# A GNN layer whose h is transposed by the TensorE, against one whose h is accumulated transposed in PSUM on top of a copied x

## The chip, the cores and the metric

The kernel runs on one core of one Trainium2 chip. The metric is the device time of one execution in microseconds (us); a profiled execution also gives a span, which is the time between its first and last recorded instruction. A nanosecond is ns.

## What is computed

```
agg = jax.ops.segment_sum(x[src], dst, num_segments=N_NODES)
h = x + agg
h = jax.nn.relu(h @ W1 + b1)
h = h @ W2 + b2
...
x = _layernorm(x + relu(h), axis=-1)
```

x is 50000 x 512 in fp32, W1 and W2 are 512 x 512, and there are 25000 edges, sorted by dst. The dst values are 50000 times the square of a uniform number, so they crowd at small node numbers: the first 512 nodes receive 2559 edges, and from the middle on 512 nodes receive between 108 and 203.

## The kernel before

**Tiling.** Nodes are worked on in 98 groups of 512 (4 tiles of 128 nodes; the last group has 3 tiles of 112). Groups run in one loop on every engine, and the code of `body(g, ...)` on each engine works on group g's two matrix products while it prepares h of group g+1. The order of instructions on each engine is that in which `body` is written out; semaphores tie the engines together.

**Gathering.** Edges are read in windows of 128 consecutive edges that start at the granule of 32 edges in which a tile's first edge lies. Before, each tile of 128 nodes has a `first` window: SyncE (SP) loads its 128 (src, dst) pairs, VectorE (DVE) works out local node numbers and row indices, GpSimd (POOL) issues an indirect DMA that fetches only the rows of x whose edges fall in the tile, ScalarE (ACT) rounds them into a high part in fp32r, POOL subtracts to get the low part, and DVE builds a 128 x 128 one-hot matrix. TensorE (PE) multiplies: the one-hot is the stationary operand, the 512-wide gathered rows are the moving one, and high and low part make two matmuls (L873, L875) into a bank `ps_agg`. DVE adds x and writes h in SBUF (L651). Where a tile has more edges than one window holds, all four tiles go through `extra` rounds (windows, matmuls and additions into h, L679). Counted from the sorted dst, there are 9, 2 and then ten times 1 such rounds in groups 0 to 11, 21 in all, and none from group 12 on.

**Transposes.** PE transposes h in 16 matmuls of 128 columns each per group (L899), into `ps_T`; ACT copies each bank to `hT_hi` (L470) and DVE takes the rest to `hT_lo` (L718).

**Products.** Each product of a 128 x 128 weight block is three matmuls (hi x hi, hi x lo, lo x hi; L861 to L863, 512 columns wide). The first product makes 48 matmuls per group, in four blocks m = 0 to 3 of 12. The second makes 48 as well, in four tiles t = 0 to 3 of 12. ACT applies the bias b1 and the ReLU twice (L477, L481), to get the hidden value and its high part. DVE adds b2 to the second product's bank into `pre` (L733), then takes the ReLU and adds x (L741), takes statistics (L748), and POOL, ACT and a DMA finish the group.

**Between the products.** PE's `body` holds, in this order: the first product (m = 0 to 3), the front two `first` windows of group g+1, tile 0, the back two windows, tile 1, half an extra round if there is one, tile 2, the rest of the extra rounds, half of the transposes, tile 3, the other half of the transposes.

Of the kernel before, what the change touches and what calls it, by code (L numbers as in the profile page):

```python
# [13 lines left out]
P = 128  # L22
TILES = 4
FRONT, BACK = (0, 1), (2, 3)
GRAN = 32
PER_WINDOW = P // GRAN
RING = 4
NO_NODE = 65536.0
FAR = float(1 << 20)
# [4 lines left out]
PIECE = 2048  # L34

# [14 lines left out]
class Windows:  # L50

    def __init__(self, name, ahead, width, sb, sem, gath_hi, gath_lo):
        self.ahead = ahead
        self.rec = sb(name + "_rec", [P, TILES, 2], I32)
        self.rec_low = sb(name + "_rec_low", [P, TILES])
        self.local = sb(name + "_local", [P, TILES])
        self.outside = sb(name + "_outside", [P, TILES])  # L60
        self.far = sb(name + "_far", [P, TILES])
        self.row_idx = sb(name + "_row_idx", [P, TILES], I32)
        self.gath = sb(name + "_gath", [P, TILES, width])
        self.gath_hi, self.gath_lo = gath_hi, gath_lo
        self.onehot = sb(name + "_onehot", [P, TILES, P], F32R)
        self.rec_loaded = sem(name + "_rec_loaded")
        self.idx_step = sem(name + "_idx_step")
        self.idx_ready = sem(name + "_idx_ready")
        self.gathered = [sem(f"{name}_gathered_{j}") for j in range(TILES)]
        self.hi_ready = sem(name + "_hi_ready")  # L70
        self.lo_ready = sem(name + "_lo_ready")
        self.onehot_ready = sem(name + "_onehot_ready")
        self.agg_done = sem(name + "_agg_done")
        self.added = sem(name + "_added")

    def round_before(self, n, j):

        return (n if self.ahead else n - 1) * TILES + j + 1


def gnn_layer(nc, x, edges, W1, b1, W2, b2, tile_low, consts, edge_no, in_piece, out):
# [6 lines left out]
    FULL, TAIL = (P, TILES), (tail_rows, tail_tiles)  # L88
    last_granule = n_gran_all - PER_WINDOW
# [4 lines left out]
    with ctx:  # L94
# [6 lines left out]
        def sem(name):  # L101
# [3 lines left out]
        const = sb("const", [P, (3 + 2 * TILES) * P])  # L105
        ident, before, node_no = (const[:, i * P:(i + 1) * P] for i in range(3))
        low_row = const[:, 3 * P:(3 + TILES) * P]
        high_row = const[:, (3 + TILES) * P:]
# [14 lines left out]
        n_gran = sb("n_gran", [1, TILES * P], I32)  # L123
        n_round = sb("n_round", [1, TILES * P], I32)
        most_rounds = sb("most_rounds", [1, P], I32)
        n_extra = sb("n_extra", [1, P])
        n_extra_col = sb("n_extra_col", [P, 1])
        extra_row = sb("extra_row", [1, P], I32)
        start_row = sb("start_row", [1, TILES * P], I32)
# [6 lines left out]
        first = Windows("first", 0, D, sb, sem, sb("gath_hi", [P, TILES, D], F32R),  # L136
                        sb("gath_lo", [P, TILES, D], F32R))
        extra = Windows("extra", 1, D, sb, sem, sb("extra_gath_hi", [P, TILES, D], F32R),
                        sb("extra_gath_lo", [P, TILES, D], F32R))
# [4 lines left out]
        h = sb("h", [P, TILES, D])  # L144
        hT_hi = sb("hT_hi", [P, K, TILES * P], F32R)
        hT_lo = sb("hT_lo", [P, K, TILES * P], F32R)
        hid = sb("hid", [P, 2, TILES * P])
        hid_hi = sb("hid_hi", [P, K, TILES * P], F32R)
        hid_lo = sb("hid_lo", [P, K, TILES * P], F32R)
        pre = sb("pre", [P, 2, D])  # L150
# [8 lines left out]
        ps_g1 = [ps(f"ps_g1_{i}") for i in range(2)]  # L159
        ps_g2 = [ps(f"ps_g2_{i}") for i in range(2)]  # L160
        ps_agg = [ps(f"ps_agg_{i}") for i in range(2)]
        ps_T = [ps(f"ps_T_{i}") for i in range(2)]

        behind = [t[:, k, :] for t in (hT_hi, hT_lo, hid_hi, hid_lo) for k in range(K)]
        assert 2 * GC <= len(behind)
# [3 lines left out]
        piece_no = h[:, :, :].rearrange("p a d -> p (a d)")[:, 0:PIECE]  # L169
        earlier = extra.gath[:, :, :].rearrange("p a d -> p (a d)")[:, 0:PIECE]  # L170

# [27 lines left out]
        w_ready = sem("w_ready")  # L199
        setup_step = sem("setup_step")  # L200
# [3 lines left out]
        T_done = sem("T_done")  # L204
# [4 lines left out]
        hid_lo_ready = sem("hid_lo_ready")  # L209
        g2_done = sem("g2_done")  # L210
        g2_read = sem("g2_read")
        res_step = sem("res_step")
        norm_step = sem("norm_step")
        norm_ready = sem("norm_ready")
        factor_step = sem("factor_step")
# [7 lines left out]
        def extra_rounds(eng, g):  # L223

            return extras_before(eng, g), extras_before(eng, g + 1)

        def extras_before(eng, g):
            return eng.value_load(extra_row[0:1, bass.ds(g, 1)], min_val=0, max_val=1 << 20)

        def for_groups(eng, body):  # L230


            body(0, FULL, FULL, first_group=True)
            body(1, FULL, FULL)
            if full > 3:
                with eng.Fori(2, full - 1) as g:
                    body(g, FULL, FULL)
            body(full - 1, FULL, TAIL if tail_tiles else None)
            if tail_tiles:
                body(full, TAIL, None)  # L240
# [7 lines left out]

        def if_unsorted(eng):

            eng.wait_ge(order_known, 1)
            return eng.If(eng.value_load(unsorted[0:1, 0:1], min_val=0, max_val=n_sort) > 0)

# [4 lines left out]
        def _(sp):  # L258
# [43 lines left out]
            def load_record(w, g, skipped, last_used):  # L302

                starts = []
                for j in range(TILES):


                    start = sp.value_load(start_row[0:1, bass.ds(g + P * j, 1)], min_val=0, max_val=last_granule)
                    if skipped is not None:
                        start = (start + skipped * PER_WINDOW).with_bounds(min_val=0, max_val=last_granule)  # L310
                    starts.append(start * GRAN)
                if last_used is not None:
                    sp.wait_ge(w.idx_ready, last_used)
                for j in range(TILES):
                    sp.dma_start(w.rec[:, j, :], by_dst[bass.ds(starts[j], P), :]).then_inc(w.rec_loaded, 16)  # L315
                sp.dma_start(w.rec_low[:, :], tile_low[bass.ds(g, 1), :].partition_broadcast(P)
                             ).then_inc(w.rec_loaded, 16)

            def load_group(g, shape, slot_used):

                load_x(g, shape, slot_used)
                if isinstance(g, int) and g == 0:
                    sp.wait_ge(table_ready, 1)
                    load_record(first, 0, None, None)
                    sp.wait_ge(table_ready, 2)
                    load_extra(0)
                load_record(first, g + 1, None, g + 1)
                if not (isinstance(g, int) and g == 0):
                    load_extra(g)

            def load_extra(g):
                e0, e1 = extra_rounds(sp, g)
                with sp.If(e1 > e0):
                    with sp.Fori(e0, e1) as e:
                        load_record(extra, g, e - e0 + 1, e + extra.ahead)

            for g in range(min(RING, full)):
                load_group(g, FULL, False)
            if full > RING:
                with sp.Fori(RING, full) as g:  # L340
                    load_group(g, FULL, True)
            if tail_tiles:
                load_group(full, TAIL, full >= RING)
# [3 lines left out]
        def _(pool):  # L347
            nc.gpsimd.memset(minus_half[:, :], -0.5).then_inc(zeroed, 1)
            nc.gpsimd.memset(ones[:, :], 1.0).then_inc(zeroed, 1)
            nc.gpsimd.memset(first.gath[:, :, :], 0.0).then_inc(zeroed, 1)  # L350
            nc.gpsimd.memset(extra.gath[:, :, :], 0.0).then_inc(zeroed, 1)
            pool.wait_ge(zeroed, 4)
# [23 lines left out]
            def gather(w, n, again=True):  # L376
                pool.wait_ge(w.idx_ready, n + 1 + w.ahead)
                for j in range(TILES):
                    if again:
                        wait_alone(pool, w.lo_ready, w.round_before(n, j))  # L380
                    nc.gpsimd.indirect_dma_start(  # L381
                        out=w.gath[:, j, :], out_offset=None, in_=x,
                        in_offset=bass.IndirectOffsetOnAxis(ap=w.row_idx[:, j:j + 1], axis=0),
                        bounds_check=last_row, oob_is_err=False).then_inc(w.gathered[j], 16)

            def split_gathered(w, n):
                for j in range(TILES):
                    pool.wait_ge(w.hi_ready, (n + w.ahead) * TILES + j + 1)
                    pool.wait_ge(w.agg_done, w.round_before(n, j))
                    nc.gpsimd.tensor_tensor(w.gath_lo[:, j, :], w.gath[:, j, :],  # L390
                                            w.gath_hi[:, j, :].bitcast(F32),
                                            ALU.subtract).then_inc(w.lo_ready, 1)
# [604 lines left out]
```

## Time and profile before

| | before |
|---|---|
| median of 3 runs | 2760.41 us (2758.89 to 2760.47) |
| the profiled execution, time | 2759.89 us |
| the profiled execution, span | 2757.9 us |
| PE busy | 2631.4 us, 95% |
| DVE busy | 1980.8 us, 72% |
| ACT busy | 1225.9 us, 44% |
| POOL busy | 1404.1 us, 51% |
| granted TensorE clock, mean | 0.974 of full speed |
| DMA moved | 261.21 MB |

Durations of matmuls in the profile overlap, since they are pipelined: the distance from one start to the next is what one costs, and a duration is not. The same holds for weight loads (PEld), which run beside matmuls.

### The profile page before, as it was taken

The page shows a single profiled execution, that of the slowest core. Times are in us where ns is not written, and L with a number is a line of the kernel's source. Part 1 is how long each engine was busy: PE and PEld are TensorE (multiplying, and loading weights), DVE is VectorE, ACT ScalarE, POOL GpSimd, SP SyncE. Part 2 cuts the span into 40 slices and gives each one's busy share as a digit, 9 for nine tenths or more (in the row PEclk, how much of TensorE's full clock was granted, in tenths as well). Part 3 has the DMA queues.
Part 4 walks back from the last instruction along what each step waited for, and adds up shares of the span by engine and source line. Part 5 has one row for each costly group of instructions (what it writes and reads, how often), then busy time and mean ns, then how long its engine had stood idle before and what let it go on. Part 6 is the DMA issues. An engine that isn't in the chain of part 4 may idle for free.

```text
span 2757.9 us, 54364 instructions
## 1 busy us (share of the span) xinstructions
PE 2631.4 (95%) x11932; PEld 2122.5 (77%) x11933; DVE 1980.8 (72%) x3951; ACT 1225.9 (44%) x2047; POOL 1404.1 (51%) x1603
## 2 busy tenths in 40 slices
PE   3479999999999999999999999999999999999998
PEld 2257777888888888888888888888888888888886
DVE  6668777777777777777777777777777777777775
ACT  2234454444444445444444444444454444444443
POOL 3447777445445455454454454454554554544543
PEclk6589999999999999999999999999999999999999
DMA  4224223232332332332322322323323223223221
GB/s 132 54 72 139 94 91 110 92 120 93 102 114 79 108 109 77 110 95 86 108 92 85 107 87 92 106 78 97 104 72 104 94 79 104 89 85 104 86 80 59
DMA packets 231366, 261.21 MB, mean 95 GB/s; under 512 B 117345, under 2 KB 117345, under 8 KB 231328
## 3 DMA queue, kind: packets, MB, share of 16 engines
q1 hardware_dynamic: 141696, 107.18, 13.2%
q10 hardware_dynamic: 51568, 102.41, 9.9%
q0 software_dynamic: 38080, 51.39, 6.7%
q14 instruction: 16, 0.13, 0.0%
q8 instruction: 6, 0.10, 0.0%
HBM read 231.92 MB, written 102.86 MB: 121 GB/s over the span
## 4 chain that ended last, share of the span: by engine, by line
PE 92%; issue 2%; DVE 2%; DMA 1%; POOL 1%; DVEq 0%; SPq 0%; POOLq 0%; ACT 0%; ACTq 0%
PE ps_g L861 26%; PE ps_g L862 26%; PE ps_g L863 26%; PE ps_T L899 6%; PE ps_agg L873 4%; PE ps_agg L875 4%; DMA extra_gath<-in_x,extra_row_idx 1%; POOL extra_gath L381 1%; DVE h L679 0%; DVE extra_gath_lo L666 0%; PE ps_g L846 0%; DMA following<-in_edges 0%; DVE first_onehot L631 0%; DMA first_gath<-in_x,first_row_idx 0%; SPq L315 0%
## 5 line engine op out<-in xcount | busy, mean ns | idle before, releaser
L470 ACT CAST hT_hi<-ps_T 128x512 fp32r<-128x512 f32 x392 | 210.8, 589 | 951.5 <-PE ps_T L899 951.5
L861 PE MATMUL ps_g<-w_hi,hid_hi 128*128 128x512 f32 x1564 | 629.4, 402 | 2.6 <-DVE hid_lo L724 2.6
L861 PE MATMUL ps_g<-hT_hi,w_hi 128*128 128x512 f32 x1568 | 629.0, 401 | 0.0
L862 PE MATMUL ps_g<-w_lo,hid_hi 128*128 128x512 f32 x1564 | 621.7, 397 | 0.0
L863 PE MATMUL ps_g<-hT_hi,w_lo 128*128 128x512 f32 x1568 | 621.1, 396 | 0.0
L862 PE MATMUL ps_g<-hT_lo,w_hi 128*128 128x512 f32 x1568 | 620.8, 396 | 0.0
L863 PE MATMUL ps_g<-w_hi,hid_lo 128*128 128x512 f32 x1564 | 616.8, 394 | 0.0
L724 DVE TENSOR_TENSOR hid_lo<-hid,hid_hi 128x512 fp32r<-128x512 f32 x392 | 375.6, 958 | 317.8 <-ACT hid_hi L481 280.2
L407 POOL TENSOR_TENSOR inv_std<-var_eps,minus_half 128x4 f32<-128x4 f32 x98 | 105.2, 1074 | 964.4 <-DVE var_eps L760 964.2
L390 POOL TENSOR_TENSOR gath_lo<-first_gath,gath_hi 128x512 fp32r<-128x512 f32 x388 | 575.6, 1514 | 3.9 <-ACT gath_hi L456 3.9
L381 POOL DMA_INDIRECT first_gath<-in_x,first_row_idx x392 | 407.8, 1040 | 133.8 <-issue 91.5
L477 ACT ACTIVATE hid<-ps_g,b_col 128x512 f32<-128x512 f32 x392 | 270.3, 690 | 457.1 <-PE ps_g L863 452.3
L733 DVE TENSOR_TENSOR pre<-ps_g,b_all 128x512 f32<-128x512 f32 x391 | 269.2, 688 | 150.3 <-PE ps_g L863 150.2
L863 PEld LDWEIGHTS ps_g<-w_hi,hid_lo 128*128 128x128 f32 x1564 | 294.7, 188 | 73.2
L863 PEld LDWEIGHTS ps_g<-hT_hi,w_lo 128*128 128x128 f32 x1568 | 295.6, 188 | 71.0
L861 PEld LDWEIGHTS ps_g<-w_hi,hid_hi 128*128 128x128 f32 x1564 | 294.3, 188 | 71.7 <-DVE hid_lo L724 3.0
L862 PEld LDWEIGHTS ps_g<-hT_lo,w_hi 128*128 128x128 f32 x1568 | 296.5, 189 | 67.0
L861 PEld LDWEIGHTS ps_g<-hT_hi,w_hi 128*128 128x128 f32 x1568 | 295.9, 189 | 67.2
L862 PEld LDWEIGHTS ps_g<-w_lo,hid_hi 128*128 128x128 f32 x1564 | 294.7, 188 | 66.5
L718 DVE TENSOR_TENSOR hT_lo<-ps_T,hT_hi 128x512 fp32r<-128x512 f32 x392 | 258.5, 680 | 91.9 <-ACT hT_hi L470 91.8
L741 DVE SCALAR_TENSOR_TENSOR rows<-pre,rows 128x512 f32 (+1 forms) x391 | 277.4, 709 | 26.4 <-DVE pre L733 15.1
L489 ACT ACTIVATE rows<-rows,shift,inv_std (+1 forms) x391 | 286.1, 809 | 10.6 <-POOL shift L413 10.6
(85 smaller groups left out, 2750.2 us busy)
## 6 DMA issues: line engine op xcount, KB each, us to landing
rows<-in_x SPq DMA_DIRECT2D x97, 1024.0 KB, 5.4
out<-rows ACTq DMA_DIRECT2D x97, 1024.0 KB, 5.2
first_rec<-by_dst SPq DMA_DIRECT2D x396, 1.0 KB, 1.7
first_gath<-in_x,first_row_idx POOLq DMA_INDIRECT x392, 4.2
rows<-in_W SPq DMA_DIRECT2D x2, 1024.0 KB, 8.3
first_rec_low<-in_tile_low SPq DMA_DIRECT2D x99, 2.0 KB, 2.5
extra_rec<-by_dst SPq DMA_DIRECT2D x84, 1.0 KB
extra_gath<-in_x,extra_row_idx POOLq DMA_INDIRECT x84, 2.7
```

What stands on the lines that cost most here:

```text
L381: nc.gpsimd.indirect_dma_start(out=w.gath[:, j, :], out_offset=None, in_=x, in_offset=bass.IndirectOffsetOnAxis(ap=w.row_idx[:, j:j + 1], ...
L390: nc.gpsimd.tensor_tensor(w.gath_lo[:, j, :], w.gath[:, j, :], w.gath_hi[:, j, :].bitcast(F32), ALU.subtract).then_inc(w.lo_ready, 1)
L470: nc.scalar.copy(hT_hi[:, k, 0:c], ps_T[k % 2][:, 0:c]).then_inc(hT_hi_ready, 1)
L477: nc.scalar.activation(hid[:, m % 2, 0:c], ps_g1[m % 2][:, 0:c], ACT.Relu, bias=b1_col[:, m:m + 1])
L489: nc.scalar.activation(y, y, ACT.Identity, bias=shift[0:r, j:j + 1], scale=inv_std[0:r, j:j + 1]).then_inc(normed, 1)
L718: nc.vector.tensor_tensor(hT_lo[:, k, 0:c], ps_T[k % 2][:, 0:c], hT_hi[:, k, 0:c].bitcast(F32), ALU.subtract).then_inc(hT_lo_ready, 1)
L724: nc.vector.tensor_tensor(hid_lo[:, m, 0:c], hid[:, m % 2, 0:c], hid_hi[:, m, 0:c].bitcast(F32), ALU.subtract).then_inc(hid_lo_ready, 1)
L733: nc.vector.tensor_tensor(pre[0:r, t % 2, :], ps_g2[t % 2][0:r, :], b2_all[0:r, :], ALU.add).then_inc(g2_read, 1)
L741: nc.vector.scalar_tensor_tensor(y, pre[0:r, t % 2:t % 2 + 1, :], 0.0, y, ALU.max, ALU.add).then_inc(res_step, 1)
L861: nc.tensor.matmul(out_, a_hi, b_hi, start=start, stop=False)
L862: nc.tensor.matmul(out_, a_hi, b_lo, start=False, stop=False)
L863: return nc.tensor.matmul(out_, a_lo, b_hi, start=False, stop=stop)
```

## The change

A group now has two units of 256 nodes (`UNITS = 2`, `UNIT = 256`) where it had four tiles for the gathering; the products keep their tiles. x comes a second time, transposed and blocked by the host (`xT`), 1 MB per group. ACT copies it into two banks `ps_hT` that each hold two of the four k blocks of 256 nodes; then PE adds the aggregates onto it without a start flag. In these matmuls the gathered rows are the stationary operand (128 x 128), and a one-hot of 128 edges x 256 nodes is the moving one, so that the bank holds h transposed. ACT and DVE drain the banks to `hT_hi` and `hT_lo` as they did with `ps_T`.

Each unit (side) has a window slot `base`, and further windows alternate between the slots `even` and `odd`. Row numbers are taken from the loaded record directly, so every window fetches all its 128 rows; edges outside the unit fall out because their one-hot row is zero. Counted from the sorted dst, the units need 196 base windows and 99 further ones: 13 and 6 in the two units of group 0, 5 and 3 in group 1, 3 and 3 in group 2, 2 and 2 in groups 3 to 6, 1 and 1 in groups 7 to 22, 16 spread over groups 23 to 34, and 2 after that.

b2 is copied by ACT into the bank of the second product before its matmuls, which then add onto it; DVE's addition of b2 is gone. ACT writes the hidden value back into its bank, where DVE reads it. ACT loads the bank, PE adds onto it, and there are now three banks for each product.

```diff
-            def aggregate(w, upto, shape, tiles):
...
-                    nc.tensor.matmul(ps_agg[j % 2][0:r, :], w.onehot[:, j, 0:r], w.gath_hi[:, j, :],
-                                     start=True, stop=False)
...
-                    last = nc.tensor.transpose(ps_T[k % 2][:, j * r:(j + 1) * r],
-                                               h[0:r, j, k * P:(k + 1) * P], ident[0:r, 0:r])
...
+            def onto_hT(part, onehot):
+
+                for k in range(K):
+                    last = matmul(ps_hT[k // 2][:, (k % 2) * UNIT:(k % 2 + 1) * UNIT],
+                                  part[:, k * P:(k + 1) * P], onehot[:, :], False, True)
+                return last
+
+            def further_window(w, use, window=0):
+                pe.wait_ge(w.onehot_ready, use + 2)
+                pe.wait_ge(w.lo_ready, use + 2)
+                onto_hT(w.hi, w.onehot)
+                onto_hT(w.lo, w.onehot).then_inc(w.agg_done, 1)
+
+            def aggregate(s, g):
+
+                w = sides[s].base
+                pe.wait_ge(hT_seeded, (g * UNITS + s + 1) * 2)
+                pe.wait_ge(w.onehot_ready, g + 2)
+                pe.wait_ge(w.lo_ready, g + 2)
+                onto_hT(w.hi, w.onehot)
+                first_further(pe, s, g, further_window)
+                rest_further(pe, s, g, further_window)
+                onto_hT(w.lo, w.onehot).then_inc(w.agg_done, 1)
...
+            def seed_hT(s, g):
+
+                act.wait_ge(xT_loaded, 16 * (g + 1))
+                for i in range(2):
...
+                        act.wait_ge(hT_lo_ready, (g * UNITS + s) * 2 + i - 1)
+                    nc.scalar.copy(ps_hT[i][:, :], xT_in[:, xT_slot(g, 2 * i, 2), s * UNIT:(s + 1) * UNIT]
+                                   ).then_inc(hT_seeded, 1)
...
+            def load_window(s, g):
+
+                def load(w, use, window):
...
+                    sp.wait_ge(w.hi_ready, use + 1)
+                    sp.wait_ge(w.local_ready, use + 1)
+                    sp.dma_start(w.rec[:, :], by_dst[bass.ds(start * GRAN, P), :]).then_inc(w.rec_loaded, 16)
...
+            def gather(w, use, window=0):
+                pool.wait_ge(w.rec_loaded, 16 * (use + 1))
+                wait_alone(pool, w.lo_ready, use + 1)
+                nc.gpsimd.indirect_dma_start(
+                    out=w.gath[:, :], out_offset=None, in_=x,
+                    in_offset=bass.IndirectOffsetOnAxis(ap=w.rec[:, 0:1], axis=0),
+                    bounds_check=last_row, oob_is_err=False).then_inc(w.gathered, 16)
```

The first place is PE's row behind the first product, up to the first tile of the second. Before, it reads the number of extra rounds and multiplies two windows:

```order
L228 TENSOR_LOAD extra_row
L228 ISA x2
L228 TENSOR_LOAD extra_row
L228 ISA x2
L873 MATMUL ps_agg<-gath_hi,first_onehot 128x512
L875 MATMUL ps_agg<-gath_lo,first_onehot 128x512
L873 MATMUL ps_agg<-gath_hi,first_onehot 128x512
L875 MATMUL ps_agg<-gath_lo,first_onehot 128x512
```

After the change the same place opens with one unit's base window, high part, and then the number of `even` uses, a branch, and one further window (`side_even`), which is skipped where the unit has none:

```order
L787 MATMUL ps_hT<-side_base_onehot,side_base_hi 128x256 x4
L236 TENSOR_LOAD uses_row
L236 ISA x2
L236 TENSOR_LOAD uses_row
L236 ISA x2
L252 COMPARE_AND_BRANCH
L803 REGISTER_ALU
L787 MATMUL ps_hT<-side_even_onehot,side_even_hi 128x256 x4
L787 MATMUL ps_hT<-side_even_onehot,side_even_lo 128x256 x4
```

Behind it come two more register loads, a loop over the `odd` and later `even` windows, and four matmuls of the base window's low part. Four matmuls of 512 columns have become eight of 256, there is a branch inside them, and the same piece stands again between tiles 1 and 2; the transposes are in PE's row no more.

The second place is ACT's row in the loop, behind the branch over further windows of the first unit. Before, ACT has here the normalising of group g-1, its store, and the four copies of the transposed h (the last three read alike):

```order
L489 ACTIVATE rows<-rows,shift,inv_std 128x512
L494 ISA
L495 REGISTER_ALU
L496 ISA
L496 DMA out<-rows 128x4x512
L469 REGISTER_ALU
L470 CAST hT_hi<-ps_T 128x512
```

Now it drains the first unit's banks, waits, copies x for the second unit into them, and only then goes on to half of the normalising and to a copy of b2:

```order
L258 UNCONDITIONAL_BRANCH
L471 REGISTER_ALU
L472 CAST hT_hi<-ps_hT 128x2x256 x2
L462 ISA
L463 ISA
L463 COPY ps_hT<-xT_in 128x512
L463 ISA
L463 COPY ps_hT<-xT_in 128x512
L498 ISA
L498 ACTIVATE rows<-rows,shift,inv_std 128x512
```

The two units share the two banks, so the copy of x for the second stands behind PE's work on the first and ahead of PE's work on the second.

## Rows read from the trace of the kernel before

**Rows 1.** The page, busy time of each engine, and PE's clock in 40 slices.

```profile
PE 2631.4 (95%) x11932; PEld 2122.5 (77%) x11933; DVE 1980.8 (72%) x3951; ACT 1225.9 (44%) x2047; POOL 1404.1 (51%) x1603
PEclk6589999999999999999999999999999999999999
```

**Rows 2.** The page, the chain that ended last, by engine.

```profile
PE 92%; issue 2%; DVE 2%; DMA 1%; POOL 1%; DVEq 0%; SPq 0%; POOLq 0%; ACT 0%; ACTq 0%
```

**Rows 3.** Timeline of PE, one group: start us, us, engine, line, operation.

```profile
1504.31 0.48 PE L861 MATMUL ps_g<-hT_hi,w_hi 128*128 128x512 f32 x1
...
1515.63 0.39 PE L873 MATMUL ps_agg<-gath_hi,first_onehot 128*128 128x512 f32 x1
...
1516.57 0.40 PE L861 MATMUL ps_g<-w_hi,hid_hi 128*128 128x512 f32 x1
...
1520.28 0.40 PE L861 MATMUL ps_g<-w_hi,hid_hi 128*128 128x512 f32 x1
...
1525.89 1.04 PE L899 MATMUL ps_T<-const,h 128*128 128x128 f32 x8
1526.68 0.48 PE L861 MATMUL ps_g<-w_hi,hid_hi 128*128 128x512 f32 x1
...
1530.38 0.48 PE L861 MATMUL ps_g<-hT_hi,w_hi 128*128 128x512 f32 x1
```

**Rows 4.** Timeline of PE, last group, whose first product is 336 columns wide.

```profile
2729.16 0.40 PE L861 MATMUL ps_g<-hT_hi,w_hi 128*128 128x336 f32 x1
...
2731.20 0.32 PE L861 MATMUL ps_g<-hT_hi,w_hi 128*128 128x336 f32 x1
...
2736.72 0.39 PE L861 MATMUL ps_g<-w_hi,hid_hi 128*112 128x512 f32 x1
```

**Rows 5.** Timeline of PEld (weight loads), last group.

```profile
2730.17 0.19 PEld L861 LDWEIGHTS ps_g<-hT_hi,w_hi 128*128 128x128 f32 x1
2730.28 0.19 PEld L862 LDWEIGHTS ps_g<-hT_lo,w_hi 128*128 128x128 f32 x1
```

**Rows 6.** Timeline of ACT, one group, in order of time.

```profile
1530.22 1.08 ACT L470 CAST hT_hi<-ps_T 128x512 fp32r<-128x512 f32 x2 [2.62 <-PE ps_T L899]
...
1534.63 2.17 ACT L456 CAST gath_hi<-first_gath 128x512 fp32r<-128x512 f32 x4
...
1542.49 0.68 ACT L481 ACTIVATE hid_hi<-ps_g,b_col 128x512 fp32r<-128x512 f32 x1
1543.06 2.93 ACT L489 ACTIVATE rows<-rows,shift,inv_std  x4
```

**Rows 7.** The page, a group of DVE: count, busy us, mean ns, idle before.

```profile
L733 DVE TENSOR_TENSOR pre<-ps_g,b_all 128x512 f32<-128x512 f32 x391 | 269.2, 688 | 150.3 <-PE ps_g L863 150.2
```

**Rows 8.** Chain in order of time, one of nine extra rounds of group 0.

```profile
53.19 0.70 DVE extra_gath_lo L666
...
58.87 2.40 DMA extra_gath<-in_x,extra_row_idx
...
62.38 0.70 DVE extra_gath_lo L666
```

**Rows 9.** Timeline of POOL, one issue in the next round.

```profile
66.75 1.00 POOL L381 DMA_INDIRECT extra_gath<-in_x,extra_row_idx  x1 [0.30 <-issue]
```

**Rows 10.** The page, DMA issues: count, KB each, us from issue to landing.

```profile
first_rec<-by_dst SPq DMA_DIRECT2D x396, 1.0 KB, 1.7
```

**Rows 11.** Timeline of DVE: the table of extra rounds is ready.

```profile
21.38 0.28 DVE L610 CAST extra_row<-ps_g 1x128 int32<-1x128 f32 x1 [0.68 <-PE ps_g L854]
```

**Rows 12.** Timeline of PE: the first products of groups 0, 1, 7 and 12 begin.

```profile
135.25 0.78 PE L861 MATMUL ps_g<-hT_hi,w_hi 128*128 128x512 f32 x1
...
189.00 0.48 PE L861 MATMUL ps_g<-hT_hi,w_hi 128*128 128x512 f32 x1
...
366.39 0.48 PE L861 MATMUL ps_g<-hT_hi,w_hi 128*128 128x512 f32 x1
...
513.52 0.48 PE L861 MATMUL ps_g<-hT_hi,w_hi 128*128 128x512 f32 x1
```

More of the change, by code:

```diff
@@ L34 @@
 PIECE = 2048
+BANK_OF = (0, 1, 2, 0)
 def plan(n_nodes):
@@ L322, in load_group, with load_windows @@
+            def load_windows(g):
+                for s in range(UNITS):
+                    load_window(s, g)(sides[s].base, g, 0)
                 if isinstance(g, int) and g == 0:
-                    sp.wait_ge(table_ready, 1)
-                    load_record(first, 0, None, None)
                     sp.wait_ge(table_ready, 2)
[L326 to L343, printed above, removed]
+                for s in range(UNITS):
+                    first_further(sp, s, g, load_window(s, g))
@@ new lines, in load_windows @@
+                for s in range(UNITS):
+                    rest_further(sp, s, g, load_window(s, g))
+            load_xT(0)
+            sp.wait_ge(table_ready, 1)
+            load_windows(0)
+            load_x(0, FULL, False)
+            for g in range(1, RING):
+                load_xT(g)
+                load_windows(g)
+                load_x(g, FULL, False)
+            with sp.Fori(RING, groups - 1) as g:
+                load_xT(g)
+                load_windows(g)
+                load_x(g, FULL, True)
@@ L482, in hidden, with seed_g2, normalise @@
+                nc.scalar.activation(b[:, 0:c], b[:, 0:c], ACT.Relu,
                                      bias=b1_col[:, m:m + 1]).then_inc(hid_hi_ready, 1)
-            def normalise(g, shape):
+            def seed_g2(g, t):
+                if not isinstance(g, int) or g or t == 3:
+                    act.wait_ge(g2_read, g * TILES + (1 if t == 3 else t - 2 if t else 0))
+                nc.scalar.copy(ps_g2[BANK_OF[t]][:, :], b2_all[:, :]).then_inc(g2_seeded, 1)
+            def normalise(g, shape, tiles):
@@ L485, in normalise @@
                 r, n = shape
                 act.wait_ge(norm_ready, g + 1)
[L487 to L490 removed]
+                for j in tiles:
+                    if j < n:
+                        y = rows[0:r, slot(g, j), :]
+                        nc.scalar.activation(y, y, ACT.Identity, bias=shift[0:r, j:j + 1],
+                                             scale=inv_std[0:r, j:j + 1]).then_inc(normed, 1)
@@ L837, in _ @@
         def _(pe):
-            pe.sem_inc(extra.agg_done, extra.ahead * TILES)
-            pe.wait_ge(zeroed, 4)
+            for side in sides:
+                for w in side.slots:
+                    pe.sem_inc(w.agg_done, 1)
+            pe.wait_ge(zeroed, 2)
             pe.wait_ge(falls_step, 2)
-            nc.tensor.matmul(ps_agg[0][0:1, 0:1], n_falls[:, :], ones[:, 0:1], start=True,
+            nc.tensor.matmul(ps_hT[0][0:1, 0:1], n_falls[:, :], ones[:, 0:1], start=True,
                              stop=True).then_inc(falls_summed, 1)
@@ L856, in _, with matmul @@
+            last.then_inc(rowed, 1)
             pe.wait_ge(table_ready, 2)
+            for bank in ps_hT + ps_g2:
+                nc.tensor.matmul(bank[:, :], ones_r[:, :], behind[0], start=True, stop=True).then_inc(primed, 1)
             pe.wait_ge(w_ready, 1)
+            def matmul(out_, a, b, start, stop):
+                return nc.tensor.matmul(out_, a, b, start=start, stop=stop, skip_group_check=True)
             def product(out_, a_hi, a_lo, b_hi, b_lo, start, stop):
-                nc.tensor.matmul(out_, a_hi, b_hi, start=start, stop=False)
@@ L891, in h_is_whole @@
-            def h_is_whole(g, e1):
-                pe.wait_ge(first.added, (g + 1) * TILES)
-                pe.wait_ge(extra.added, (e1 + extra.ahead) * TILES)
-            def transposes(g, shape, k):
-                r, n = shape
-                pe.wait_ge(hT_lo_ready, g * K + (k - 1 if k > 1 else 0))
-                for j in range(n):
-                    last = nc.tensor.transpose(ps_T[k % 2][:, j * r:(j + 1) * r],
-                                               h[0:r, j, k * P:(k + 1) * P], ident[0:r, 0:r])
-                last.then_inc(T_done, 1)
+                matmul(out_, a_hi, b_hi, start, False)
@@ L965 @@
     n_nodes, n_edges = x.shape[0], src.shape[0]
+    d = x.shape[1]
     full, tail_rows, tail_tiles = plan(n_nodes)
+    groups = full + (1 if tail_tiles else 0)
     GC = -(-(-(-n_edges // GRAN) + PER_WINDOW) // P)
```

658 lines of the change are left out of this document (268 added, 390 removed).

## The prediction

> **What bounds the kernel now.** The page comes first: PE is busy 95% of the span, DVE 72%, ACT 44%, POOL 51%, and PE's clock is at full speed from the fourth of 40 slices on [rows 1]. The chain that ended last is PE for 92% [rows 2]. The share alone doesn't say whether PE waits a little in every group, so the timeline of one group comes next [rows 3]. The group runs from the start of its first product at 1504.31 to the next at 1530.38, 26.07 us, and no row in it has idle time. It divides as follows. The first product with what follows the switch from transposes takes 11.32 us for 48 matmuls. Two windows take 0.94 us; tile 0 and two more windows take 3.71 together, of which twelve matmuls of 0.234 are 2.81 and the windows 0.90; tiles 1 and 2 take 5.61. Eight transposes take 0.79, tile 3 takes 2.91, eight more transposes 0.79. The stretches with a switch from 128-column transposes carry about 0.085 us more than 12 or 48 times the usual distance: 2.91 against 2.81. So 96 product matmuls cost 22.48 us (0.234 each), the eight window matmuls 1.84, and the transposes 0.79 + 0.79 + 2 x 0.085 = 1.75. PE is the bound, without a wait, and only work taken from PE counts there. The start is different: the first product of group 0 begins at 135.25, that of group 1 only at 189.00, that of group 7 at 366.39 and of group 12 at 513.52 [rows 12]. Groups 7 to 12 thus take 29.4 us each where a clean one takes 26.07, because of the extra rounds.
>
> **What PE does in a clean group after.** The products stay. The transposes go: -1.75 us. The eight window matmuls of 512 columns become 16 of 256 (two base windows, high and low, four k blocks). No matmul of 256 columns is in the trace. The nearest rows are those of the last group: 36 matmuls of 336 columns in 2736.72 - 2731.20 = 5.52 us, 0.153 each [rows 4]. That is 0.456 ns per column, as 0.234/512 = 0.457 is, so the cost goes with the columns and 256 of them take 0.117. The bound from below is the columns at 2.4 GHz, 0.107. From above there is the weight load, which every matmul needs: a load lasts 0.19 us on the page of the profile, but two of them started 0.11 apart when nothing held them [rows 5], and the 336-column matmuls, each with its own load, ran at 0.153. So a load isn't paced at 0.19 and the real ceiling lies between 0.11 and 0.153. I take 0.117, and keep 0.107 and 0.140. Then 16 x 0.117 = 1.87 us: what the windows cost before. The group becomes 22.48 + 1.87 = 24.35 us, 1.72 less.
>
> The Trainium skill, "TensorE: Matmul & The Clock Gate", section "LDWEIGHTS (loading the stationary operand)", gives a load as its columns over 1.2 ns, and its "Back-to-back issue gap" gives N/2.4 + 2.5 ns: 107 and 109 ns here. By the page a 512-column matmul would be 216 ns, and this trace has 234, so the measured slope is kept; by the page's figure the sum below would come out some 19 us lower.
>
> **Whether anything else now holds PE.** I lay a clean group out from its first product at 0, with PE at 11.25 when the first product ends, 12.2 after the first unit's windows, 17.8 after two tiles, 18.7 after the second unit's, 24.3 at the end. The seed of the second unit is the tightest new wait. ACT has its two hidden activations of block 3 (0.58 apart) from 11.4 to 12.6, drains two banks at 0.54 each [rows 6] until 13.8; DVE follows with the low parts at 0.69 [rows 7], the duration of its other passes over a bank, until 14.7; ACT copies x into the banks, which no row shows. The nearest rows are copies from SBUF, four in 2.17 us, and from PSUM, two in 1.08 [rows 6]; I take 0.6 each and bound it by 0.5 and 1.2. The seeds are there at 15.4, and at 16.6 with the upper bound; PE asks at 17.8. The b2 copy for tile 3 follows half of the normalising (four tiles take 2.93 us [rows 6]) at about 17.5, and PE asks at 21.5. The second drain ends at about 20.9 on DVE and the next first product asks at 24.3. ACT's work becomes 12.5 us (1225.9/98) plus four seeds, four b2 copies, less two rounded windows: about 16 of 24.3 us. DVE loses eight operations of 0.69 and gains two low parts of windows: below 60%. POOL loses four subtractions and two gathers. All of it lies beside PE and I cost it at nothing. On PE the two register loads ahead of the windows leave no gap now (1515.63 follows the first product at the usual distance [rows 3]), so the loads and branches between the base window's high and low part are costed at nothing too; without that cover I'd count, from the 0.30 us that POOL idles between two issues [rows 9], some 0.5 us twice a group. SP and ACT get one DMA of 1 MB more per group. Records for the next group are loaded a body ahead and base rows have over 10 us to land.
>
> **What is added.** Each further window is eight matmuls of 256, 0.94 us of PE. In groups 7 to 34 there are 32 + 16 = 48 of them, and at most one per unit nearly always, in the `even` slot that is gathered a body ahead, so they cost only PE. Where a unit has two, the `odd` window's high part stands in ACT's row behind block 3, and its low part on DVE behind that: ready about 4.0 us after the first product ends, while PE asks at 1.4. That is a stall of 2.6, and about 2.3 for the second unit: 4.9 us in each of groups 3 to 6. With three windows per unit about 6.
>
> **The start.** In group 0 before, one extra round took 62.38 - 53.19 = 9.2 us for four windows at once [rows 8]. After, a unit's windows go through two slots, and a slot's round trip is: record issue 0.5 and landing 1.7 [rows 10], a gather's issue 1.3 (0.3 idle and 1.0) [rows 9] and its landing 2.4 [rows 8], high part 0.6, and registers about 0.8. That is 7.3 us for two windows. The table is ready at 21.7 [rows 11] and the first `odd` window's high part at about 33.6. The first unit (13 further) then needs five more round trips, 36.5, and 4 us to finish, to 74; drain and seed 3.5; the second unit (6 further) two round trips and the finish, 20 us, and the last drain. The first product begins at 100 instead of 135.25. The next interval holds group 1's windows (5 and 3, with two round trips in the open), partly at the low clock: 50 us, to 150 (before 189.00). Then 24.35 + 5.6 + 6 = 36 for group 2 and 4 x (24.35 + 3.74 + 4.9 = 33.0) for groups 3 to 6: 318. One (1,1) interval of 24.35 + 1.87 = 26.2 brings group 7's product to 344 (before 366.39), and five more bring group 12's to 475 (before 513.52).
>
> **The sum.** From there: ten intervals of 26.2 to group 22, 737; twelve of 24.35 with 16 windows, 307, to group 34, 1044; 62 of 24.35 with two windows, 1511.6, to group 96, 2556; one of 24.35 to the last group, 2580.5. Before, the last group's first product began 28.7 us ahead of the end (2729.16 [rows 4] to 2757.9), and DVE's bias step of 0.69 with its 0.15 of wait [rows 7] goes from that tail: 27.9. The span is 2608.5 against 2757.9. The profiled execution's time was 2.0 us above its span, and 0.5 under the median of the runs, so 2611 us.
>
> **Rivals.** (a) PE gets a new wait in every group, by the seed of the second unit or a branch that empties PE's queue. Against it are 2.4 us of slack and the missing gaps now. One us per group gives 98 us: about 2709. (b) Slower than before: the weight loads pace the short matmuls. There are (196 + 99) x 8 = 2360 of them, and at the 0.19 us that a load lasts they cost 2360 x 0.071 = 168 us more: 2779. It decides from 0.180 us per matmul (0.117 + 149/2360). For it speaks only the duration in the rows, and against it the 0.11 between two loads. (c) The transposes' time isn't returned because further windows and stalls eat it. The 48 windows (45 us) are in the sum, so the start and groups 1 to 6 would have to lose 149 us more. Trips of 14 us instead of 7.3 lose 50 us in group 0 and 13 in group 1, and stalls of 12 us instead of 5 to 6 in groups 2 to 6 another 34, which is 97 and still not enough: 2708, and 2760 only with both doubled again. (d) The start alone is worse: trips of 10 us and stalls of twice the size in groups 1 to 6 give 30 + 25 us, 2666, which I count with the main case.
>
> **Chances.** Main case, with its unknown sizes, 0.85; (a) 0.08; (b) 0.05; (c) 0.02. The low end is 0.107 per matmul, -24 us: 2587, and the start may also be some us better: 2580. The high end is 0.140, +54, or (d), +55: 2666; to keep a part of (a) in, I go to 2685. Below 0.2% (5.5 us) this kernel's runs can't tell from no change. Faster 0.93, same 0.01, slower 0.06.
>
> **What would show it.** Right: no `ps_T`; the distance of the 256-column matmuls near 0.117; a clean group of 24.3 us between starts of first products; no PE idle in the clean part; the first product near 100; PE's idle before window matmuls only in the first seven groups. Wrong: idle time before `ps_hT` matmuls in clean groups with ACT's x copy as the releaser (a), 256-column distances of 0.15 or more (b), a first product of group 0 later than 120 (d), a group-12 product later than 500.

## The result: slower by 3.4%, where 5.4% faster was forecast

| | before | changed |
|---|---|---|
| median | 2760.15 us | 2853.41 us |
| runs | 2758.89 to 2760.47 | 2852.12 to 2857.61 |
| span of the profiled execution | 2757.9 us | 2850.3 us |

The ratio of the times is 1.0341, with a 95% interval of 1.0323 to 1.0359. The forecast was 2611 us, 2580 to 2685.

The page of the changed kernel shows PE, DVE and POOL less busy than before, and ACT busier. These are its busy times, the clock in 40 slices, and the chain that ended last (compare [rows 1, 2]):

```profile
PE 2609.3 (92%) x11786; PEld 2137.1 (75%) x11787; DVE 1445.9 (51%) x2972; ACT 1572.6 (55%) x2649; POOL 580.2 (20%) x994
...
PEclk9698899999999999999999999999999999999999
...
PE 90%; issue 5%; DMA 2%; DVEq 1%; DVE 1%; ACT 0%; SPq 0%; ACTq 0%; POOLq 0%; POOL 0%
PE ps_g L787 79%; PE ps_hT L787 10%; DMA side_odd_gath<-in_x,side_odd_rec 1%; DVEq L236 1%; DMA side_odd_rec<-by_dst 1%; DVE side_odd_lo L667 0%; ACT side_odd_hi L453 0%; DVE rows L697 0%; DMA following<-in_edges 0%; ACTq L236 0%; PE ps_g L768 0%; SPq L236 0%; ACT ps_g L483 0%; SPq L330 0%; DVE side_odd_local L660 0%
```

"issue" has grown from 2% to 5% of the chain: time in which the engine waits for nothing that the profile shows. The clock row reads full speed, yet it rounds. The product matmuls of the second product, `ps_g<-w_hi,hid_hi` and its two siblings, have a mean of 412, 410 and 409 ns on the changed kernel's page, where the first product's have 396. The timeline of PE shows why. Where [rows 3] had a group without a gap, it now reads (start us, us, engine, line, operation, and in brackets idle time and its releaser):

```profile
1503.26 0.40 PE L787 MATMUL ps_g<-w_hi,hid_lo 128*128 128x512 f32 x1
1503.49 0.64 PE L787 MATMUL ps_hT<-side_base_onehot,side_base_hi 128*128 128x256 f32 x4
1505.87 0.74 PE L787 MATMUL ps_hT<-side_base_onehot,side_base_lo 128*128 128x256 f32 x4 [1.74 <-issue]
1506.45 0.39 PE L787 MATMUL ps_g<-w_hi,hid_hi 128*128 128x512 f32 x1
1506.68 0.40 PE L787 MATMUL ps_g<-w_lo,hid_hi 128*128 128x512 f32 x1
1506.91 0.44 PE L787 MATMUL ps_g<-w_hi,hid_lo 128*128 128x512 f32 x1
1507.15 0.63 PE L787 MATMUL ps_g<-w_hi,hid_hi 128*128 128x512 f32 x1
1507.58 0.63 PE L787 MATMUL ps_g<-w_lo,hid_hi 128*128 128x512 f32 x1
...
1510.56 0.40 PE L787 MATMUL ps_g<-w_hi,hid_lo 128*128 128x512 f32 x1
...
1524.82 0.63 PE L787 MATMUL ps_hT<-side_base_onehot,side_base_hi 128*128 128x256 f32 x4
1525.29 0.64 PE L787 MATMUL ps_hT<-side_base_onehot,side_base_lo 128*128 128x256 f32 x4
1525.76 0.39 PE L787 MATMUL ps_g<-w_hi,hid_hi 128*128 128x512 f32 x1
```

Two things are to be seen. In the second unit's aggregate (1503.49) there are 1.74 us of idle time between the base window's high and low parts, and in the first unit's (1524.82), which is the same code, there is none. And from 1507.15 to 1510.56 the matmuls start 0.43 us apart, where they have 0.234 otherwise. The granted clock of that stretch is 0.50, the 1.2 GHz level (the columns: us, busy time and count of PE, PEld, DVE, ACT and POOL, clock, DMA share, GB/s):

```profile
1507.15:1510.56 3.41, 3.41 (x10) 2.65 (x8) 1.38 (x3) 1.75 (x4) 0.00 (x0) 0.50 0.98 381
```

The clock fell behind the gap, and that cost 8 x 0.19 = 1.5 us more. From one first unit's aggregate to the next a clean group takes 26.4 us where the clock holds, and 27.9 where it falls; in groups 35 to 96 it falls in 35 of 62 (two of the 62 have a further window and a gap of 0.8 us).

The 256-column matmuls themselves do what was forecast: four of them take 1525.29 - 1524.82 = 0.47 us, 0.117 each.

What the sequencer of PE does in that gap is in the view of the line that reads the table of window counts, between 1502 and 1506.6 (operation, count, then min/median/max in ns, first and last start):

```profile
L236 PEldq FUSED_REGOPS  x8: 46/98/151, 1502.3 to 1505.3; - x8
L236 PEldq TENSOR_LOAD <-uses_row x4: 296/298/304, 1502.4 to 1505.0; - x4
L258 PEldq COMPARE_BRANCH  x1: 202/202/202, 1505.6 to 1505.6; - x1
```

Four table loads with their register work run from 1502.3 to 1505.5, the second branch follows at 1505.6, and behind it the low-part matmuls begin, at 1505.87. In the first unit of the same group, whose matmuls begin at 1496.95, the same four loads start 3.2 us ahead of them:

```profile
L236 PEldq TENSOR_LOAD <-uses_row x4: 298/299/307, 1493.8 to 1496.4; - x4
```

And this is ACT around the second unit's loads:

```profile
1498.62 1.07 ACT L472 CAST hT_hi<-ps_hT 128x512 fp32r<-128x512 f32 x2 [0.24 <-issue]
1501.14 1.13 ACT L463 COPY ps_hT<-xT_in 128x512 f32 x2 [1.44 <-DVE hT_lo L681]
```

The copies of x for the second unit end at 1502.27, and PE's first table load starts at 1502.4. PE isn't late for the seeds: its array is busy until 1503.49. But its sequencer, the part that reads instructions ahead of the array and hands them on, stands at the wait for the seeds until 1502.3. Only then does it begin on 3.5 us of register work and branches, with 1.2 us of product matmuls and 0.47 us of window matmuls to cover it.

### The profile page after: what moved, and what is told of

The parts are those of the page before. It is cut to its first block, busy times and chain, and to the rows that moved or that the text cites. A ratio compares the mean times of both kernels' runs of the same rounds, so it can differ in the third digit from the quotient of the medians.

```text
span 2850.3 us, 62600 instructions
## 1 busy us (share of the span) xinstructions
PE 2609.3 (92%) x11786; PEld 2137.1 (75%) x11787; DVE 1445.9 (51%) x2972; ACT 1572.6 (55%) x2649; POOL 580.2 (20%) x994
## 4 chain that ended last, share of the span: by engine, by line
PE 90%; issue 5%; DMA 2%; DVEq 1%; DVE 1%; ACT 0%; SPq 0%; ACTq 0%; POOLq 0%; POOL 0%
PE ps_g L787 79%; PE ps_hT L787 10%; DMA side_odd_gath<-in_x,side_odd_rec 1%; DVEq L236 1%; DMA side_odd_rec<-by_dst 1%; DVE side_odd_lo L667 0%; ACT side_odd_hi L453 0%; DVE rows L697 0%; DMA following<-in_edges 0%; ACTq L236 0%; PE ps_g L768 0%; SPq L236 0%; ACT ps_g L483 0%; SPq L330 0%; DVE side_odd_local L660 0%
## 5 line engine op out<-in xcount | busy, mean ns | idle before, releaser
L787 PE MATMUL ps_g<-w_lo,hid_hi 128*128 128x512 f32 x1564 | 640.5, 410 | 0.0
L787 PE MATMUL ps_g<-w_hi,hid_lo 128*128 128x512 f32 x1564 | 639.6, 409 | 0.0
L482 ACT ACTIVATE hid_hi<-ps_g,b_col 128x512 fp32r<-128x512 f32 x392 | 270.0, 689 | 620.7 <-PE ps_g L787 620.7
L687 DVE TENSOR_TENSOR hid_lo<-ps_g,hid_hi 128x512 fp32r<-128x512 f32 x392 | 269.9, 689 | 465.4 <-ACT ps_g L483 465.4
L697 DVE SCALAR_TENSOR_TENSOR rows<-ps_g,rows 128x512 f32 (+1 forms) x391 | 269.7, 690 | 363.7 <-PE ps_g L787 336.9
L681 DVE TENSOR_TENSOR hT_lo<-ps_hT,hT_hi 128x512 fp32r<-128x512 f32 x392 | 252.6, 686 | 306.9 <-ACT hT_hi L472 306.9
L472 ACT CAST hT_hi<-ps_hT 128x512 fp32r<-128x512 f32 x392 | 210.7, 590 | 216.5 <-PE ps_hT L787 200.9
L490 ACT COPY ps_g<-b_all 128x512 f32<-128x512 f32 x391 | 229.5, 587 | 162.5 <-DVE rows L697 156.2
L463 ACT COPY ps_hT<-xT_in 128x512 f32 (+1 forms) x392 | 221.3, 591 | 170.0 <-DVE hT_lo L681 151.8
L395 POOL DMA_INDIRECT side_base_gath<-in_x,side_base_rec x196 | 212.4, 1084 | 468.2 <-issue 446.2
```

The lines of the kernel that those rows point to most:

```text
L395: nc.gpsimd.indirect_dma_start(out=w.gath[:, :], out_offset=None, in_=x, in_offset=bass.IndirectOffsetOnAxis(ap=w.rec[:, 0:1], axis=0), bo ...
L463: nc.scalar.copy(ps_hT[i][:, :], xT_in[:, xT_slot(g, 2 * i, 2), s * UNIT:(s + 1) * UNIT]).then_inc(hT_seeded, 1)
L472: nc.scalar.copy(hT_hi[:, 2 * i:2 * i + 2, s * UNIT:(s + 1) * UNIT], ps_hT[i][:, :]).then_inc(hT_hi_ready, 1)
L482: nc.scalar.activation(hid_hi[:, m, 0:c], b[:, 0:c], ACT.Relu, bias=b1_col[:, m:m + 1])
L490: nc.scalar.copy(ps_g2[BANK_OF[t]][:, :], b2_all[:, :]).then_inc(g2_seeded, 1)
L681: nc.vector.tensor_tensor(hT_lo[:, at[0], at[1]], ps_hT[i][:, :].rearrange("p (k n) -> p k n", k=2), hT_hi[:, at[0], at[1]].bitcast(F32), ...
```

## Where the 242 us went

The span is 2850.3 us against the 2608.5 forecast. The distances between the first unit's aggregates in successive groups give the parts:

| part | forecast | measured | over |
|---|---|---|---|
| first product begins | 100 | 107.7 | 8 |
| group 2's windows | 36 | 42.9 | 7 |
| groups 3 to 6 | 4 x 33.0 = 132 | 164.2 | 32 |
| groups 7 to 22 | 419.5 | 423.3 | 4 |
| groups 23 to 34 | 307 | 317.1 | 10 |
| groups 35 to 96 | 1511.6 | 1688.9 | 177 |

That is 238 of the 242. In groups 3 to 6, 8 us over in each, PE waits 4.3 us twice for the `odd` windows where 2.6 and 2.3 were forecast, 3.7 in all; most of the rest is the clock, which is 0.88 between 201 and 370 us. Of the 177, 62 x 2.0 = 124 are the gap and the four low-part matmuls behind it, which take 0.58 us where the first unit's take 0.47, and 35 x 1.5 = 53 the clock.

## The experiments

The theory to be tested (A): the gap is the register work behind a late wait; it goes when the work is done before the wait, or when the wait stands later. Its rivals: the branch itself empties PE's queue (B), or PE waits for data (C).

**Table values read ahead of the wait.** In both aggregates, PE alone:

```diff
 w = sides[s].base
+c0, c1 = even_uses(pe, s, g)
+f0, f1 = odd_uses(pe, s, g)
 pe.wait_ge(hT_seeded, (g * UNITS + s + 1) * 2)
 ...
 onto_hT(w.hi, w.onehot)
-first_further(pe, s, g, further_window)
-rest_further(pe, s, g, further_window)
+with pe.If(c1 > c0):
+    further_window(sides[s].even, c0)
+with pe.If(f1 > f0):
+    ...
 onto_hT(w.lo, w.onehot).then_inc(w.agg_done, 1)
```

> PE reads its four table values ahead of the wait for the seeds in each aggregate, not behind it; nothing else changes. Theory A (PE's sequencer is held at the seed wait of the second unit until about 1.2 us before PE has drained its queue, and then still has some 3.2 us of table loads and branches to do before it can hand on the low-part matmuls; the 1.74 us gap and the fall of the clock behind it come from that): the gap goes, a clean group takes 24.4 us instead of 26.4 and 27.9, the clock stays at full speed, and the time falls by about 190 us to 2660. Rival B (a branch itself empties PE's queue, wherever the values are read): the gap stays, 2850. Rival C (PE waits for data, the seeds or windows come late): the gap stays, 2850.

Measured: 2656.65 us, 0.9629 of the kernel before (0.9613 to 0.9645). The timeline of its PE around a second unit (the same columns):

```profile
1522.66 0.40 PE L787 MATMUL ps_g<-w_hi,hid_lo 128*128 128x512 f32 x1
1522.89 0.63 PE L787 MATMUL ps_hT<-side_base_onehot,side_base_hi 128*128 128x256 f32 x4
1523.37 0.64 PE L787 MATMUL ps_hT<-side_base_onehot,side_base_lo 128*128 128x256 f32 x4
1523.85 0.39 PE L787 MATMUL ps_g<-w_hi,hid_hi 128*128 128x512 f32 x1
```

There is no gap. And its busy times by stage from 600 to 2600 us (us, then PE busy and count, PEld, DVE, ACT, POOL, clock, DMA share, GB/s):

```profile
600.00:2600.00 2000.00, 2000.00 (x9330) 1645.16 (x9329) 1122.91 (x2284) 1258.79 (x2138) 422.93 (x759) 1.00 0.45 152
```

PE is busy all the time at full clock, and a clean group takes 24.32 us, where the prediction's sum had 24.35. All branches are still there, so B falls. Nothing that brings the data was moved, so C falls. 196.8 us of the changed kernel's time come from where four loads stand.

**The second unit's aggregate one tile later.**

```diff
 second_product(g, shape, 1)
+second_product(g, shape, 2)
 if then:
     aggregate(1, g + 1)
-second_product(g, shape, 2)
 second_product(g, shape, 3)
```

> The second unit's aggregate on PE moves from between tiles 1 and 2 to between tiles 2 and 3, 2.8 us later; same instructions. Theory A: the sequencer has 2.8 us more ahead of it, the 1.74 us gap goes; the drain behind it has only tile 3 (2.8 us) to hide in and may cost up to 0.5 us at the next first product, so a clean group takes 24.4 to 24.9 and the time is 2660 to 2700. Rival B (the branch empties the queue wherever it stands): the gap stays, 2850 or more. Rival C (seeds late): the gap goes as well.

Measured: 2628.8 us, 0.9526 (0.951 to 0.9542), below what was expected. A clean group takes 24.32 us here too, so the drain behind it costs nothing. The 28 us under the run before come from groups 1 to 6, which take 35.8 to 37.2 us here in place of 41 where a unit has two further windows: with 2.8 us more ahead of it, PE waits less for the second unit's odd window (1.5 us of idle time instead of 4.3), and behind that shorter wait the clock stays at 1.00.

**Two more loads, behind the wait and ahead of it.** Each run adds one line to the second unit's aggregate, whose values aren't used:

```diff
 onto_hT(w.hi, w.onehot)
+if s == 1:
+    odd_uses(pe, s, g)
 first_further(pe, s, g, further_window)
```

> Two more table loads on PE in the second unit's aggregate, behind the seed wait; their values are not used. Theory A: the gap of each group grows by two loads, about 1.3 us (a load with its register work is 0.65 us in the trace), also in groups with a further window, which have none now; about 95 x 1.3 = 124 us more, with more falls of the clock on top: 2975 to 3040. Rival C (late data): no change, 2853. Rival B (branches alone): no change, 2853.

Measured behind the wait: 3027.47 us, 1.0967 (1.0948 to 1.0985).

```profile
1522.97 0.64 PE L787 MATMUL ps_hT<-side_base_onehot,side_base_hi 128*128 128x256 f32 x4
1526.70 1.22 PE L787 MATMUL ps_hT<-side_base_onehot,side_base_lo 128*128 128x256 f32 x4 [3.09 <-issue]
```

The gap grew from 1.74 to 3.09 us, by 1.35 for two loads. A clean group takes 28.9 to 30.5 us, and the clock is 0.93 from 1200 to 2500 us.

The other run has the same line ahead of `pe.wait_ge(hT_seeded, ...)`:

> The same two more table loads on PE in the second unit's aggregate, but ahead of the seed wait. Theory A: they are done while the sequencer would be held anyway, so no change, 2853. A rival by which each load costs PE its time wherever it stands: 124 us more, 2977.

Measured ahead of the wait: 2777.4 us, 1.0066 (1.0049 to 1.0082). The two loads cost nothing there, as expected; but the time is 76 us below the changed kernel's, which wasn't expected.

```profile
1508.45 0.64 PE L787 MATMUL ps_hT<-side_base_onehot,side_base_hi 128*128 128x256 f32 x4
1510.60 0.74 PE L787 MATMUL ps_hT<-side_base_onehot,side_base_lo 128*128 128x256 f32 x4 [1.52 <-issue]
1511.18 0.40 PE L787 MATMUL ps_g<-w_hi,hid_hi 128*128 128x512 f32 x1
```

The gap is 1.52 us instead of 1.74, and with it the clock stays at 1.00: all clean groups take 26.15 us, none 27.9. The view of the table's line shows why the gap is shorter: behind the wait PE has four loads again, but only six pieces of register work where the changed kernel has eight. Those that come ahead of the two loads for the odd windows are gone; the added loads, which read the same two values, stand behind two such pieces already. They take 0.1 us each. The same holds for the two loads behind the wait, so that these added 1.35 us.

```profile
L236 PEldq FUSED_REGOPS  x6: 46/148/151, 1507.3 to 1510.1; - x6
```

What follows is that most of the 76 us are the clock, which a gap of 1.52 doesn't bring down here and one of 1.74 does in over half of the groups.

**Two of the four loads ahead.** Only `c0, c1` are read before the wait; the two for the odd windows stay behind it.

> The changed kernel with only two of PE's four table loads moved ahead of the seed wait. Theory A, dose: the gap of 1.74 us shrinks by two loads, 1.3 us, to about 0.4; the clock doesn't fall behind so short a gap; a clean group takes 24.8 us, and the time is 2695, between 2657 (four ahead) and 2853 (none ahead), but not in the middle, since the falls of the clock go whole. If gap and clock loss were in proportion: 2755.

Measured: 2687.98 us, 0.9738 (0.9721 to 0.9754).

```profile
1505.65 0.64 PE L787 MATMUL ps_hT<-side_base_onehot,side_base_hi 128*128 128x256 f32 x4
1506.52 0.74 PE L787 MATMUL ps_hT<-side_base_onehot,side_base_lo 128*128 128x256 f32 x4 [0.23 <-issue]
```

The gap is 0.23 us, somewhat less than expected: two loads moved take 1.51 off it, 0.75 each. A clean group takes 24.85 us, and the clock is 1.00 from 600 to 2600. With the runs before it makes a series:

| gap in a clean group | mean clock, 1200 to 2500 us | clean group | time |
|---|---|---|---|
| none (four loads ahead) | 1.00 | 24.3 us | 2656.65 |
| 0.23 (two ahead) | 1.00 | 24.85 | 2687.98 |
| 1.52 (none ahead, two idle ones added ahead) | 1.00 | 26.15 | 2777.4 |
| 1.74 (changed kernel) | 0.96 | 26.4 or 27.9 | 2853.41 |
| 3.09 (two added behind) | 0.93 | 28.9 to 30.5 | 3027.47 |

**DVE's table values earlier.** What remained open were groups 3 to 6, 41 us against 33 forecast. The chain of the changed kernel in order of time, from the end of hidden block 3 to the odd window (columns: start us, us, what; `DVEq L236` is DVE's sequencer at the table):

```profile
213.92 0.07 DVE hid_lo L687
213.99 0.04 issue
214.03 0.30 DVEq L236
...
216.14 0.31 DVEq L236
...
217.03 0.17 DVE side_odd_local L660
...
217.49 0.70 DVE side_odd_lo L667
218.19 0.14 issue
218.32 2.90 PE ps_hT L787 x12
```

3.0 us of register work and branches on DVE stand between 214.03 and 217.03, and PE idles 4.3 us. This kernel has the aggregate one tile later as above, and:

```diff
 hidden(g, shape, 2)
+if then:
+    v0 = rest_values(dve, 0, g + 1)
 hidden(g, shape, 3)
 if then:
-    rest_further(dve, 0, g + 1, place(0, g + 1))
+    rest_with(dve, 0, place(0, g + 1), v0)
     drain_hT(0, g + 1)
```

and the same for the second unit, ahead of the second residual.

> On top of the kernel with the second unit's aggregate moved behind tile 2: DVE reads the four table values of the further windows ahead of its wait for hidden block 3 (first unit) and ahead of its second residual (second unit), not behind them. Theory A, for DVE: its four table loads, 3.0 us in a row between the low part of block 3 and the placing of the odd window, are what makes PE wait 4.3 us before the odd window in groups 3 to 6; the wait falls to about 1.6 us, those groups from 36 to 37 us to 33 or 34, about 20 us less in all, 2609. Rival (PE waits for ACT's high part or for the gathered rows, which come at the same time): 2629.

Measured: 2613.38 us, 0.9466 (0.945 to 0.9482). Groups 3 to 6 take 31.9 to 33.5 us. The wait fell from 4.3 to 3.0 us for the first unit, not to 1.6, and from 1.5 to 0.4 for the second. ACT and DVE around a first unit's odd window give the reason for the 3.0:

```profile
237.15 0.62 ACT L465 CAST side_odd_hi<-side_odd_gath 128x512 fp32r<-128x512 f32 x1 [1.51 <-DMA side_odd_gath<-in_x,side_odd_rec]
```

```profile
236.85 0.69 DVE L699 TENSOR_TENSOR hid_lo<-ps_g,hid_hi 128x512 fp32r<-128x512 f32 x1 [1.40 <-issue]
237.91 0.68 DVE L679 TENSOR_TENSOR side_odd_lo<-side_odd_gath,side_odd_hi 128x512 fp32r<-128x512 f32 x1
```

The loads weren't finished when hidden block 3 was ready and hold up its low part by 1.4 us. But they aren't what bounds the wait now. ACT waits until 237.15 for the gathered rows, its high part ends at 237.77, and DVE begins the low part of the window, which needs it, at 237.91. With the gather landing as it does, no load less on DVE could make the window ready more than 0.14 us sooner. So DVE's loads were worth 1.3 us of this wait, and the rest is the landing of the gather; the expectation had named it as a rival, and each of the two has a part. No run here issues the gather earlier.

**Both.** The same with PE's four values ahead of the wait as well:

> The same, and PE too reads its values ahead of the seed wait. Clean groups have no gap left in PE, so by theory A PE's part adds nothing: 2609, within 3 us of the run without it. If PE's own loads still cost something in groups 1 to 6, up to 10 us less.

Measured: 2607.82 us (2604.54 to 2609.75), 0.9446 (0.943 to 0.9462): 6 us less, from groups 1 to 6 (42.2, 34.6, 31.6, 33.1, 31.5 and 33.0 us, where the run without it has 42.6, 36.7, 33.5, 33.5, 33.4 and 31.9). Some 3 of the 6 are the clock and not the loads: it falls behind four of the first units' waits in the profile without PE's part and behind two with it, and groups 3 to 6 take 31.5 us without such a fall and 33.1 with one. This is near the prediction's 2611.

**The first x earlier.**

```diff
 for s in range(UNITS):
     load_window(s, g)(sides[s].base, g, 0)
 if isinstance(g, int) and g == 0:
+    load_x(0, FULL, False)
+    load_xT(1)
     sp.wait_ge(table_ready, 2)
 ...
 load_windows(0)
-load_x(0, FULL, False)
 for g in range(1, RING):
-    load_xT(g)
+    if g > 1:
+        load_xT(g)
```

> The same as the run before, and the first x and the second transposed x are loaded behind the two base records of group 0 instead of behind all its further records. Theory: the last gather of group 0 took 7.0 us instead of 3.4 because those loads of 1 MB were issued beside it; the first product starts 3.6 us earlier, at 104 instead of 107.5, and the time falls by 3 to 4 us, to 2605. Rival (the loads now delay the first gathers as much): no change.

Measured: 2605.61 us (2603.32 to 2607.36), 0.9435 (0.9419 to 0.9451). The last gather of group 0 goes from 7.2 to 3.6 us and the first product begins at 103.3 instead of 106.8 in the two profiles, as expected. In the time the two runs overlap, so that the gain isn't told apart.

The chain of the run without it and of this one, the last record and gather of group 0:

```profile
91.22 1.71 DMA side_odd_rec<-by_dst
93.77 7.23 DMA side_odd_gath<-in_x,side_odd_rec
```

```profile
90.84 2.22 DMA side_odd_rec<-by_dst
93.90 3.60 DMA side_odd_gath<-in_x,side_odd_rec
```

## Why the prediction was wrong

**The direction was wrong, by one step.** It is the sentence that "the loads and branches between the base window's high and low part are costed at nothing too", because the two register loads ahead of the windows leave no gap in the kernel before. Their cover there is the sequencer's lead over the array, and that lead isn't a constant: behind a wait that is passed late it is only what is left in the queue. The loads before the change stand behind waits that have long been passed, as the first unit's do after it, and both are free. The second unit's stand behind the seed wait. The prediction had the place and the two facts apart (the seeds at 15.4 with PE asking at 17.8; the loads), and judged the slack by the array's need and not by the sequencer's, which begins 3.5 us ahead of the low-part matmuls. That the wait ahead of the loads matters, and not the loads alone, is shown by the same line on its two sides: 250 us apart (3027.47 against 2777.4).

**The price without cover was too low.** It was 0.5 us twice a group. It is a gap of 1.74 us once, 2.0 with the slower matmuls just behind it: a table load with its register work is 0.75 us, and there are four, and two branches. This was rival (a), "a branch that empties PE's queue", at 8% and 2709. What empties it is mainly the loads: with them moved and the branches left, there is no gap.

**The clock was left out.** The gap brought it down in 35 of 60 clean groups, 1.5 us each, some 53 us. The trace of before shows a clock of 1.00 from 190 to 2750 us, and none of the rivals had such a fall. In groups 1 to 6 the clock falls too, behind the waits for the odd windows. The length of the gap alone doesn't decide it: the same 1.74 us is followed by full speed in 25 other groups, and in the kernel with all values read first, two of the four first units' waits of 3.0 us in groups 3 to 6 are followed by a fall and two are not.

**The seeds were later than laid out:** at 16.6 us into the group, not 15.4 (1502.27, with PE asking at 1503.49 = 17.8). DVE has two table loads of its own between the low part of block 3 and the drain, and stands idle there for 1.12 us; ACT's copies wait for that drain.

**The sizes that held.** The 256-column matmul by the slope of the 336-column ones [rows 4]: 0.117 against 0.117. A clean group without the gap: 24.35 against 24.32. Rival (b), the pace of the weight loads, falls by the same distance of 0.117. (Its price was slightly off: 0.19 is 0.073 above 0.117, not 0.071, which makes 2783 and not 2779.) By an estimate from the Trainium skill, "TensorE: Matmul & The Clock Gate", section "Back-to-back issue gap", the 256-column matmul would have been 109 ns; the trace has 117, so the row was the better guide. A round trip of a slot in group 0: 7.3 against 7.0 us; the first product began at 107.7 and not at 100, of which 3.6 are the last gather beside two loads of 1 MB.

**The stall of the odd windows was under-sized:** 2.6 and 2.3 forecast, 4.3 and 4.3 measured in groups 3 to 6. DVE's register work ahead of the window takes 3.0 us, and moving it took 1.3 off the first unit's wait; what is left, 3.0, ends with the gather's landing and the high part behind it.

**The forecast's sum is nearly met once that cause is taken away:** 2607.82 with PE's and DVE's loads moved and the second unit one tile later. The clean groups then agree by the mechanism, but the rest agrees in part by luck: the first product begins 7 us later than forecast, and the six groups behind it take 208 us where 218 were laid out. And it doesn't make the forecast for the change as it was made right.

## What to carry to other kernels

An instruction that costs nothing is covered by something; name it, and ask whether the wait ahead of it leaves that cover in place. For register loads and branches the cover is the sequencer's lead, so read the values before the last late wait and not between it and the work. After a change on the engine that bounds the kernel, look for "issue" in the chain and for matmuls at the slow distance before looking at busy shares.

## What the runs showed of the hardware

- A table value read into a register takes 0.75 us of PE's sequencer with its register work (0.30 of it the load), and four reads with their branches take 3.5 us on PE and 3.0 on DVE.
- Idle stretches of PE of 0.23 and 1.52 us in every group left the clock at 1.00; with 1.74 us it went to 1.2 GHz for some eight matmuls in 35 of 60 groups, and with 3.09 us the mean was 0.93. Of four waits of 3.0 us in groups 3 to 6, with all values read first, two were followed by a fall.
- A 128-row gather took 3.4 us to land in group 0, and 7.2 beside two loads of 1 MB.
- ACT's copies from SBUF into PSUM, which no row of before showed, take 0.59 us for 128 x 512.
